# The last attention of a two-layer decoder in one block: units of one head group, shift rows laid by TensorE, divisions in three goes

**Profiler page.** The page is one execution under the profiler, slowest core; times in us unless marked ns, Lnnn a source line. Parts: engine busy times, 40 slices in busy tenths (PEclk is TensorE's granted clock), DMA queues, the critical chain, the costliest instruction groups (busy, mean ns, idle before and its releaser), DMA issues. The chain is left out here.

```text
span 491.2 us, 9132 instructions; the slowest of 8 cores (487.0 to 491.2 us)
## 1 busy us (share of the span) xinstructions
PE 450.1 (92%) x3106; PEld 303.8 (62%) x3106; DVE 327.0 (67%) x748; ACT 244.6 (50%) x478; POOL 153.7 (31%) x277
## 2 busy tenths in 40 slices
PE   9699977999999969987578999999999999997996
PEld 8366664899999869976455544443434343335885
DVE  5678927999899527725589677777778787303432
ACT  4799830444433526625491354566556445562221
POOL 1074500877777331312086441111111111111000
PEclk9989999999999998989779999999999999998899
DMA  7850012333000039543500505003610410000800
GB/s 134 289 152 4 0 45 72 113 114 108 28 1 1 1 59 294 110 113 80 118 17 1 118 11 118 2 2 65 147 34 1 104 25 3 1 1 10 249 1 9
DMA packets 21240, 33.86 MB, mean 69 GB/s; under 512 B 5417, under 2 KB 13150, under 8 KB 21194
## 3 DMA queue, kind: packets, MB, share of 16 engines
q1 hardware_dynamic: 20794, 32.44, 25.4%
q0 software_dynamic: 400, 0.84, 0.8%
HBM read 20.50 MB, written 0.11 MB: 42 GB/s over the span
## 5 line engine op out<-in xcount | busy, mean ns | idle before, releaser
L1977 ACT ACTIVATE cross_p<-cross_s_ps 125x896 f32<-125x896 f32 x96 | 88.1, 917 | 87.6 <-PE cross_s_ps L1896 87.6
L2031 DVE TENSOR_TENSOR cross_top<-cross_a_ps,cross_top 125x448 f32<-125x448 f32 x158 | 91.1, 618 | 31.4 <-PE cross_a_ps L1852 30.9
L1509 POOL TENSOR_TENSOR cross_ring<-cross_ring,cross_shift 125x224 f32<-125x224 f32 x87 | 63.8, 768 | 29.2 <-ACT cross_shift L1483 18.5
L1999 POOL COPY cross_v<-all_v 125x64 f32<-125x64 f32 x96 | 22.7, 237 | 140.2 <-PE cross_o_ps L1915 140.2
L1451 PE MATMUL cross_o_ps<-cross_ctx_n,cross_ring 125*112 125x129 f32 x384 | 57.1, 276 | 0.7 <-ACT cross_ring L1494 0.7
L1915 PE MATMUL cross_o_ps<-cross_p,cross_v 125*20 125x224 f32 x768 | 55.2, 360 | 0.7 <-ACT cross_p L1977 0.7
L1451 PEld LDWEIGHTS cross_o_ps<-cross_ctx_n,cross_ring 125*112 125x112 f32 x384 | 52.2, 176 | 3.7 <-ACT cross_ring L1494 1.4
L1896 PE MATMUL cross_s_ps<-cross_s_x,all_k_both 128*128 128x448 bf16 x192 | 53.0, 358 | 0.0
L1416 PE MATMUL cross_s_ps<-cross_q,context_ctx_t 128*125 128x224 f32 x192 | 51.5, 358 | 1.5 <-PEq L31 1.5
L1896 PE MATMUL cross_s_ps<-cross_s_y,keys_k_y 128*128 128x448 bf16 x192 | 52.0, 352 | 0.0
L1852 PE MATMUL cross_a_ps<-cross_s_y,keys_k_y 128*128 128x448 bf16 x174 | 48.4, 355 | 2.3 <-DVE cross_s_y L2014 1.9
(11 more groups left out here) (346 smaller groups left out, 764.9 us busy)
## 6 DMA issues: line engine op xcount, KB each, us to landing
experts_w<-in_L_ffn_W SPq DMA_DIRECT2D x8, 512.0 KB, 9.3
cross_ctx_n<-in_ctx_n SPq DMA_DIRECT2D x4, 750.0 KB
all_k_both<-keys_k_hi SPq DMA_DIRECT2D x32, 93.8 KB
all_k_both<-keys_k_mid SPq DMA_DIRECT2D x32, 93.8 KB
cross_mask<-in_mask SPq DMA_DIRECT2D x4, 656.2 KB
keys_k_y<-all_hidden SPq DMA_DIRECT2D x4, 656.2 KB
context_ctx_t<-in_ctx_t SPq DMA_DIRECT2D x3, 750.0 KB, 10.0
experts_gu<-in_L_ffn_gate_up_w SPq DMA_DIRECT2D x4, 512.0 KB
```

The source lines that it names most:

```text
L1509: nc.gpsimd.tensor_tensor(ring[:, m % RING, :], ring[:, m % RING, :], shift[m // KT % 2][:, :], ALU.add).then_inc(shifted_p, 1)
L1977: nc.scalar.activation(p[m % NP][:, :, :], s_ps[0:KP, GU * (m % 2):GU * (m % 2) + GU, 0:GQ], ACT.Exp)\
L1999: nc.gpsimd.tensor_copy(v_1[:, m % NV, :, 0:DH], keys.v[:, n // 2, t, first:first + HU * DH] .rearrange("p (h c) -> p h c", h=HU)).then_in ...
L2031: nc.vector.tensor_tensor(top[n % 2][:, k, :], bank, top[n % 2][:, k, :], ALU.max)\
```

**Timings so far.**

| what | before |
|---|---|
| time, median of 3 | 496.53 us (496.47 to 496.83) |
| the profiled execution | 492.9 us, span 491.2 us |
| spans of the 8 cores | 487.0 to 491.2 us |
| busy TensorE, VectorE, ScalarE, GpSimd | 450.1, 327.0, 244.6, 153.7 us |
| last attention, exponentials L1977 | 96 of 917 ns, the last starts at 443.1 us |
| maxima L2031 | 158 of 618 ns, 91.1 us busy |

**Task.**

```python
def _L1_xattn_ref(q, k, v, Wqkv, bqkv, Wo, bo, key_padding_mask, attn_mask, n_heads):
    x = jnp.concatenate([q, k, v], axis=1)
    proj = (x @ Wqkv + bqkv).reshape(Bq, -1, 3, n_heads, dh)
    qp, kp, vp = proj[:, :T1, 0], proj[:, T1:T1 + T2, 1], proj[:, T1 + T2:, 2]
    scores = jnp.einsum('bqhd,bkhd->bhqk', qp, kp) / np.sqrt(dh)
    mask = key_padding_mask[:, None, None, :] | attn_mask[None, None, :, :]
    attn = jax.nn.softmax(jnp.where(mask, NEG, scores), axis=-1)
    y = jnp.einsum('bhqk,bkhd->bqhd', attn, vp).reshape(Bq, T1, Dm)
    return y @ Wo + bo
# within reference():
    x = x + _L1_xattn_ref(_layernorm(x), ctx_1024, ctx_1024, ..., mask_BxS2_bk0, mask_SxS2_bk1, 32)
```

**Patch.** A unit is now one sequence with one head group, and a step takes two key tiles of it (ST = 6 steps, NU = 16 units). The order of work (`step_of`, `tiles`) runs the first pass 9 steps ahead of the second instead of 18, with two tiles in some of the first steps. Queries, attention and output product share one block; the first unit's operand rows are made before the rest of the queries. A shift row is split where it stands after the reduction (by VectorE for the first unit, by GpSimd for the others), TensorE lays it with four small matmuls, and ScalarE copies it into the operand; the three DMAs go. The shift rows take partitions 0 to 2 of the operand, so the mask rows move by three. Splits of the later keys start after the first row's split, and row splits come ahead of them. ScalarE copies the products out, GpSimd folds them, and the divisions are made for several units at once: three times before the last unit's own, with the output product of three groups ahead of the last.

```diff
+    ST, NU = KT // 2, G * B
+    HT = HG // 2
+    NP, NV = 3, 6
...
+        LEAD, EARLY = ST + 3, ST + 1
+        END = NU * ST
+        STEPS = range(-ST, END + 4)
+        MANY = (0, NU - 6, NU - 2, NU - 1, NU)
+        SPLITS = {5: (0, 4), 6: (4, 6), 7: (6, 7), 8: (7, 8), 9: (8, 10), 10: (10, 12), 11: (12, 14), 12: (14, 16),
+                  13: (16, 17), 14: (17, 18), 15: (18, 20), 16: (20, 22), 17: (22, 24)}
...
+            return a_ps if m >= EARLY or m % 2 == 0 else s_ps[:, 2:4, :]
+        def step_of(m):
+            return m - ST if m < ST else {6: -1, 7: 0, 8: 0, 9: 1, 10: 2, 11: 2}.get(m, m - LEAD)
+        def tiles(i):
+            return [m for m in range(max(0, i + ST), min(END, i + LEAD + 1)) if step_of(m) == i]
+        def unit_at(i, first):
+            u, rest = divmod(i - first, ST)
+            return u if rest == 0 and 0 <= u < NU else None
+        def turning(i):
+            return 0 if i == -1 else unit_at(i, ST - 3 - ST) or None
+        def reducing(i):
+            return unit_at(i, -2) or None
+        def laying(i):
+            return unit_at(i, -1)
+        def ended(i):
+            return unit_at(i, ST)
...
+                sp.dma_start(bias_q[:, :], d["bias_rows"]).then_inc(bias_in, 16)
...
+                laid.third(sp)
+                sp.wait_ge(keys.k_alone, 4 * (B * NKC - keys.ALONE))
+                load_k_x(sp, 1)
+                laid.fourth(sp)
+                sp.wait_ge(keys.hid_alone, 2)
+                sp.wait_ge(scores, G * ST)
+                load_k_y(sp, 3)
+                load_k_x(sp, 2)
+                sp.wait_ge(scores, 2 * G * ST)
+                load_k_x(sp, 3)
...
+                norm.tensor(pe, n_norm, x, mean_ps, var_ps, None, lambda: keys.spread_live(pe, live_ps))
+                norm.keep_clock(spare, 3)
+                pe.wait_ge(ready, 1)
+                pe.wait_ge(norm.ready, n_norm + 1)
+                def query(g):
+                    nc.tensor.matmul(q_ps[g][:, 0:NTOK], w_rep[:, g, :, :].rearrange("p k c -> p (k c)"),
+                                     xn[:, :], start=True, stop=True).then_inc(q_ready, 1)
+                for g in range(G - 1):
+                    query(g)
+                pe.wait_ge(ones_in, 96)
                 pe.wait_ge(laid.ends_set, 4)
+                pe.wait_ge(mask_rows, G)
...
+                def lay_row(n):
+                    if n == 0:
+                        pe.wait_ge(ones_set, 3)
+                    pe.wait_ge(row_split, 4 * n + 4)
+                    for q in range(4):
+                        mm = nc.tensor.matmul(den_ps[0:3, HP * q:HP * q + HP], row[:, q, :], turner[:, :],
+                                              start=True, stop=True)
+                    mm.then_inc(row_ready, 1)
...
+                def denominators(k):
+                    first, end = MANY[k], MANY[k + 1]
+                    if k == 0:
+                        pe.wait_ge(maxed, 2 * END)
+                    else:
+                        pe.wait_ge(clamped, k)
+                    pe.wait_ge(folded, end)
...
+                    mm.then_inc(den_done, 1)
...
+                for i in STEPS:
+                    ahead = tiles(i)
+                    if 0 <= i < END:
+                        pass_b(i)
+                    if i > 0 and laying(i) is not None:
+                        lay_row(laying(i))
+                    for m in ahead if i < 0 else ahead[0:1]:
+                        pass_a(m)
+                    if i < 0:
+                        if i == 1 - ST:
+                            query(G - 1)
+                        if i == 2 - ST:
+                            pe.wait_ge(q_left, 1)
+                        if i >= 2 - ST:
+                            norm.keep_clock(s_ps[:, 0, :], 2)
+                    if turning(i) is not None:
+                        turn(turning(i))
+                    if i == -1:
+                        bias_of_values()
                         norm.keep_clock(s_ps[:, 0, :], 4)
...
+                        lay_row(0)
+                        norm.keep_clock(s_ps[:, 0, :], 4)
+                    if 1 <= i <= END:
                         product(i - 1)
...
+                    for m in ahead[1:2] if i >= 0 else ():
+                        pass_a(m)
+                    if i in (END - ST - 2, END - ST + 2, END - 2):
+                        denominators((END - ST - 2, END - ST + 2, END - 2).index(i))
+                    elif i == END + 1:
+                        pe.wait_ge(exped, END)
+                        pe.wait_ge(u_done, NU - 1)
+                        out_product(range(G - 1))
+                        norm.keep_clock(s_ps[:, 0, :], 2)
+                        denominators(3)
                 norm.keep_clock(s_ps[:, 0, :], 5)
+                pe.wait_ge(u_done, NU)
+                out_product((G - 1,)).then_inc(final, 1)
...
+                def copy_row(n):
+                    act.wait_ge(row_ready, n + 1)
+                    b, g = divmod(n, G)
+                    nc.scalar.activation(s_y[b % 3][0:3, g, :, :], den_ps[0:3, 0:GQ].rearrange("p (h s) -> p h s", s=S),
+                                         ACT.Copy).then_inc(shift_laid, 1)
+                def take_products(n):
+                    act.wait_ge(products, ST * (n + 1))
+                    if n:
+                        act.wait_ge(masked, n)
+                    nc.scalar.activation(o_copy[:, :, :], o_ps[:, 0:HT * S].rearrange("p (h s) -> p h s", s=S),
+                                         ACT.Copy).then_inc(o_taken, 1)
...
+                    nc.scalar.activation(p[m % NP][:, :, :], s_ps[0:KP, 2 * (m % 2):2 * (m % 2) + 2, 0:GQ], ACT.Exp)\
                         .then_inc(exped, 1)
...
+                    if ended(m) is not None:
+                        take_products(ended(m))
+                    b, h = divmod(m, G * ST)
+                    if b == 0 and h < HG:
+                        prepare_y(1, h)
+                    elif b == 0 and h < 2 * HG:
+                        prepare_x(1, h - HG)
+                    elif b == 0:
+                        prepare_y(2, h - 2 * HG)
+                    elif b == 1 and h < HG:
                         prepare_y(3, h)
...
+                pool.wait_ge(ones_set, 3)
...
+                def split_row(n):
+                    pool.wait_ge(row_max, n + 1)
+                    pool.wait_ge(row_ready, n)
+                    nc.gpsimd.tensor_copy(row[:, :, 0], rows[:, :]).then_inc(row_split, 1)
...
+                def fold(n):
+                    pool.wait_ge(o_taken, n + 1)
+                    nc.gpsimd.tensor_tensor(own[:, :, :], o_copy[:, :, :],
+                                            within[:, :].unsqueeze(2).broadcast_to([128, HT, S]), ALU.mult)\
+                        .then_inc(masked, 1)
+                    pool.wait_ge(masked, n + 1)
+                    nc.gpsimd.tensor_tensor(pairs[:, :, :], own[:, 0:2, :], own[:, 2:4, :], ALU.add).then_inc(paired, 1)
+                    pool.wait_ge(paired, n + 1)
+                    nc.gpsimd.tensor_tensor(sums[:, n, :], pairs[:, 0, :], pairs[:, 1, :], ALU.add).then_inc(folded, 1)
+                for m in range(END):
                     if m >= NV:
                         pool.wait_ge(products, m - NV + 1)
...
+                    n, t = divmod(m, ST)
+                    b, g = divmod(n, G)
+                    nc.gpsimd.tensor_copy(v_1[:, m % NV, :, 0:DH].rearrange("p (k h) c -> p k h c", k=2),
+                                          keys.v[:, b, 2 * t:2 * t + 2, 32 * g:32 * g + 32]
+                                          .rearrange("p k (h c) -> p k h c", h=HG)).then_inc(v_laid, 1)
+                    if m == ST - 1:
+                        pool.wait_ge(row_split, 4)
+                    if m > 2 and reducing(m - 4) is not None:
+                        split_row(reducing(m - 4))
                     for k in range(*SPLITS.get(m, (0, 0))):
                         keys.alone(pool, keys.ALONE + k // 4, k % 4)
...
+                    if m == 18:
                         pool.wait_ge(keys.k_alone, 4 * (B * NKC - keys.ALONE))
                         laid.end_x(pool, 1)
+                        keys.hide_alone(pool, 2)
+                    elif m == 21:
                         keys.hide_alone(pool, 3)
+                    if ended(m - 6) is not None:
+                        fold(ended(m - 6))
+                fold(NU - 2)
...
+                def live_and_masks():
+                    dve.wait_ge(keys.spread, 1)
+                    nc.vector.tensor_copy(live_half[:, :], live_ps[:, 0:NTOK]).then_inc(live_copied, 1)
+                    for g in range(2):
+                        nc.vector.tensor_copy(s_y[0][0:64, g, :, :], q_y[0:64, g, 0:S].unsqueeze(1)
+                                              .broadcast_to([64, HG, S])).then_inc(mask_rows, 1)
+                def live_query(g):
+                    dve.wait_ge(q_ready, g + 1)
```

(106 more changed lines are left out.)

405 lines of the change are left out of this document (192 added, 213 removed).

**Predicted.** TensorE was taken to mostly wait or fill in before the first exponential and to set the pace from there to the last; -17 + 5.5 + 4 - 2.5 + 2 - 1 = -9 us gave 487.5 us, between 481 and 494.

**After the run.** New time over old: 0.992, so faster.

The changed kernel took 492.27 us (median of 5) against 496.65 us for the kernel before in the same comparison: ratio 0.992, 95% interval 0.9896 to 0.9944. Run again on another chip it took 492.62 us against 494.19 us, ratio 0.9959 (0.9931 to 0.9987). Either kernel has some executions in which the cores of one die run at a lower clock and take over 1% longer; the medians here count them, the ratios do not. The changed kernel is faster, by some 0.4 to 0.8%, and by half or less of the 9 us that were forecast.

What follows compares the result with a forecast made beforehand.

Steps and rivals of the forecast that it cites:

- The start: From the normalised x to the attention's first exponential: first row waits for less, so that exponential comes about 17 us earlier.
- The moved tiles: Steps of the last attention: 89 first-pass tiles instead of 78 run beside the second pass, 11 x 0.5 = 5.5 us more.
- The shift rows: Steps of the last attention: fifteen layings with waits add some 4 us, seven zeroing products and their waits return 2.5.
- Two us were allowed: Steps of the last attention: GpSimd does K splits beside row splits, second-batch keys needed at step 24: 2 us of stalls.
- The fear on the other side: Row splits late on GpSimd stall TensorE 1 us in each of 15 units, second-batch keys 5 us late: 503 us.
- The tail: End of the attention: last division and output product in one block, three of four groups ahead, 1 us gained.

**Why the gain was half of what was forecast.**

The forecast was a gain of 9 us, to 487.5 us: 17 us at the start, less 9 us in the steps behind it, and 1 us at the end. Measured were 492.3 us, which lies inside the forecast range of 481 to 494 us but is a gain of only 4.4 us, and of 2.0 us by the ratio on a second chip. The main cause of the outcome: the shorter start, up to the first exponential of the attention, gains 17.6 to 18.5 us (means of the cores in two profiles), but the steps, the stretch from the first exponential to the last, lose 17.1 us, where 9 had been allowed; and the largest part of that loss is the shift rows, 5.2 us where the forecast had 1.5. On the cores at full clock the steps take 185.6 instead of 169.5 us, a loss of 16.1. The intervals between the starts of successive exponentials, numbered from 0 to 94, divide it so (a plain step takes 1.75 us, 1.37 without a first pass, and a unit's row adds 0.99):

| what | us |
|---|---|
| 11 more tiles of the first pass beside the second, 0.38 each (1.75 - 1.37) | 4.2 |
| shift rows: 15 units x 0.99 after, 7 x 1.38 before | 5.2 |
| merges held up by GpSimd: 2.45 at interval 15 (4.81 - 2.36), 0.7 at interval 9 (3.07 - 2.36) | 3.2 |
| the first six intervals, 13.63 against 6 x 1.37 + 8 x 0.38 + 0.99 = 12.25 | 1.4 |
| the last eleven, with the products for the divisions, 19.50 against 11 x 1.37 + 3 x 0.38 + 0.99 = 17.2 | 2.3 |

The mean of the cores adds about 1 us to it, of stretches in which TensorE was granted half of its clock.

**The start.** The forecast was a first exponential 17 us earlier, since the first row waits for six tiles instead of twelve, for one group's queries, and for no block border or DMA. That step was right: 17.2 us from the normalised x on the slowest core of each kernel. 9.4 of them come before the first tile (12.95 us before, 3.56 after) and 7.8 between the first tile and the first exponential (23.96 and 16.14). Putting five tiles back ahead of the first row made the start 8.8 us longer and the kernel 1% slower. The clock has a part in it that the forecast left out: in the changed kernel this second stretch takes 14.7 us on the cores that stay at full clock there, 16.0 to 16.3 on those with 3.4 us of half clock and 17.4 to 17.5 on those with 6.8, while all eight cores before had 10.2 us of half clock between the normalised x and the first exponential. What that cost them, no run shows.

**The moved tiles.** Eleven more tiles of the first pass now run beside the second. They were counted at 0.5 us each, 5.5 us in all, with the steps around the shift rows mixed into the average of a step with a first pass. A plain step with one takes 1.75 us, so each costs 0.38 us. The term was 1.3 us too large.

**The shift rows.** This is the step that failed most. "Fifteen layings with their waits add some 4 us, seven zeroing products and their waits return 2.5" makes 1.5 us net, against 5.2 measured (15 units x 0.99 us after, 7 x 1.38 before). Laying, the small matmuls that put a row where the copy can take it, costs 0.39 us a unit, 5.9 us in all. The turning, the transposition of the maxima on TensorE, was put at nothing, as if unchanged. It comes once for each of twice as many units, at the old width, and waits for a merge of two running maxima on VectorE that the kernel before did not have: 0.61 us a time. With the turning moved behind the product of the same step, the turning step took 2.21 instead of 2.36 us and the steps at full clock 182.85 instead of 185.6 us, so 0.15 us of each unit was a wait that could be filled. That the rest is TensorE's own work (the turning matmuls take 0.64 us) is argued and not shown.

**GpSimd.** Two us were allowed, since the second sequence's keys would be late after GpSimd had split them into bf16 parts. That the amount came near (3.2 us at full clock) is luck, for the mechanism was wrong. The keys were in time: intervals 23 and 24 are 1.41 and 1.75 us, as in every later unit. What stood was VectorE's merge: it took 3.05 instead of 0.62 us because GpSimd was masking a later sequence's rows, an operation of 3.01 us. With that operation moved two steps the merge took 0.62 us, the interval 2.36 instead of 4.8 to 6.3 us, and the kernel 489.2 us (ratio 0.9898). With the merge taken away and the operation left in place, VectorE's operations that read PSUM ran beside it at their usual length. The Trainium skill says in "SBUF — State Buffer", section "SBUF: two separate sides", that VectorE and GpSimd share a pair of SBUF ports as an exclusive lock, which a VectorE operation with two SBUF inputs needs against a GpSimd operation that reads SBUF; whoever starts first keeps it for the whole instruction. The traces agree: 3.05 us for the merge with two SBUF inputs, 0.62 us for a maximum with one input in PSUM, beside the same GpSimd operation.

The fear on the other side, that GpSimd's splits of the shift rows come late behind its other work, was not seen in the changed kernel, where the merge's wait covered it; with the merge gone it showed once, 1.57 us at one unit.

**The first steps and the divisions.** Nothing had been allowed for the crowded first steps, where two tiles of the first pass share a step (1.4 us), nor for the wide products for the divisions that stand between the last steps (2.3 us). Both are read from the intervals. Only the first has a run behind it: with five of those tiles moved ahead of the first row, the first six intervals took 10.03 us, against 6 x 1.37 + 3 x 0.38 + 0.99 = 10.35 by the same sum, so that nothing is left over. The end's 2.3 us were not tested by themselves. In the trace of a core at full clock the products for the divisions stand in TensorE's otherwise full row for 1.05, 0.49 and 0.26 us (from the start of L1890 to the start of the next scores at 429.81, 436.88 and 440.09 us), which is 1.8 of the 2.3; that taking them out would give this back is argued and not shown.

**The tail and the stage behind.** One us was forecast for the tail and 0.3 came (5.65 to 5.36 us). The tail runs from the last exponential to the addition into x. With the output product of all groups at once, and without the two fills, it was 6.11 us at full clock, so sending three groups ahead is worth 0.75 us. The stage behind the attention, which the change does not touch, was 1.0 to 1.7 us shorter: all eight cores before had a stretch at half clock at its begin, none or five after, and in the changed kernel it takes 39.7 us on the cores without one and 40.6 to 41.1 on those with one. Why fewer have it is open.

Start, steps, tail and stage behind, summed for the two profiles of the changed kernel: -18.5 + 17.0 - 0.3 - 1.7 = -3.5 us and -17.6 + 17.1 - 0.3 - 1.0 = -1.8 us, beside measured differences of 4.4 us and, by the second ratio, 0.0041 x 494.2 = 2.0 us.

**What to carry to other kernels.**

An item of lead work moved from a start that VectorE paces into steps that TensorE paces is not free: price it at the engine that sets the pace there, here 0.38 us a tile against 1.2 us, and count everything that comes once per unit again when units are halved, the parts that seem unchanged too. A new VectorE operation with two SBUF operands on the critical chain has to be checked against every long GpSimd operation beside it; moving one such operation by two steps was worth 2.4 us at full clock. In a stage where the engine is full, look at the intervals of one periodic instruction: the outliers name the stalls, and the plain ones price the steps.

**What the runs showed of the hardware.**

A wait of 2.3 to 2.4 us on TensorE was followed by half clock on some cores and not on others: 26 of 40 cores in the five profiles of kernels that keep the merge and the masking where they were, and none of 16 in the two kernels without that wait (the masking moved, or the merge taken away). On the cores that fell, it cost another 1.0 to 1.6 us. Whether a core falls is not decided by the program alone. In the kernel without the merge TensorE waited 1.5 us at one place on all eight cores, and none of them fell there.

A merge that starts while GpSimd is in an operation on SBUF ends 0.48 us after that operation, on all eight cores of the first profile and for three different operations: the masking of 3.01 us (the merge took 3.05 us), a key split of 1.13 us (1.3 us), and a preparation of queries of 0.94 us (1.25 us). Alone it takes 0.62 us.
